# Cross attention of a two-layer decoder, head by head before and batch by batch after, with one score matrix per head in place of query and key

## The chip, the cores and the metric

The kernel runs on one core of one Trainium2 chip. The metric is the device time of one execution in microseconds (us), smaller is better. Before the change three runs gave 1217.04, 1221.61 and 1222.33 us, a median of 1221.61 us. All of it is one program on one core; its engines (TensorE, VectorE, ScalarE, GpSimd, and SyncE for the transfers) work from queues of their own and meet at semaphores.

## What is computed

`x` is 4 batches of 512 tokens of 128 numbers. Two decoder layers follow one another, each a self attention, a cross attention and a mixture of experts, each behind a layer norm and with a residual. The change concerns the second layer's cross attention (8 heads of 128, so an inner width of 1024). Its queries are the tokens; its keys and values are 77 context tokens and the 512 tokens themselves, 589 rows per batch:

```python
xn = layernorm(ctx) * gamma_media + beta_media
ln = layernorm(layernorm(x)) * gamma_lat + beta_lat
q  = ln @ Wq + bq
k, v = split(concatenate([xn, ln], axis=1) @ Wkv + bkv)     # 589 rows
sim  = (q * 128 ** -0.5) @ k.T                               # per batch and head: 512 x 589
out  = softmax(sim) @ v
x    = x + (out of all heads) @ Wo + bo
```

All of it is float32, and the products that feed a softmax are kept near float32 precision by splitting a factor into a high part (type fp32r) and the rest.

## The kernel before

The program is a row of stages with a barrier between them. In the order of time: `attn0` and `xattn0` and the first experts (lines up to 1084, until some 360 us), `attn1_project` (L1090, 361 to 397 us, and its transfers until 413 us), `attn1_heads` (L1199, 413 to 572 us), `attn1_out_latents` (L1383, 572 to 621 us), `xattn1_heads` (L1554, 621 to 1012 us), then the second experts until 1215 us.

`attn1_project` normalizes `x` (statistics on VectorE, `norm_rstd` on GpSimd, half of the tiles scaled by VectorE in L209 and half by ScalarE in L199), transposes it on TensorE (L226), makes queries, a convolution, keys and values, splits queries and keys into three bf16 parts (L258 to L282) and sends them through memory: SyncE stores the parts of batch 0, loads them back as stacks, then stores those of batches 1 to 3. GpSimd clears the stacks with large memsets beside this. The next stage's first scores wait for these loads, and SyncE only says so when it has got past its stores.

`attn1_out_latents` finishes the self attention, makes the latents `ln` and the context rows `xn`, and leaves four tensors: `kvT_high`, `kvT_low` (128 features by 590 columns per batch, the 589 rows and one of zeros) and `kv_high`, `kv_low` (the rows with the tokens on partitions). It also folds `Wv` and `Wo` of each head into one matrix `w_vo` (L1512) and sums the output bias (L1518), scales `Wq` (L1411) and splits the first head's `Wq` and `Wk` on GpSimd (`split_query_key`, L1541).

`xattn1_heads` works through 32 units, a unit being one head and one batch; the head is the outer loop, the batch the inner one, so four units share a head. TensorE's order is written out by hand in `body` (L1699). For a unit `u` it holds, in this order: scores of query tile 0, the query projection of `u+1`, turn (transposition) of tile 2 of unit `u-1`, the last two key tiles of the attended sum of `u-2`, scores of tile 1, turn of tile 3, the key projection of `u+1`, turn 4 (the context columns), scores of tile 2, the output of `u-2`, turn 0 of `u`, scores of tile 3, the first three key tiles of the attended sum of `u-1`, turn 1 of `u`.

- `three` (L1641 to L1643) is one product near float32: high by high, high by low, low by high, in three fp32r matmuls. `project_q` and `project_k` are one `three` of 512 columns each, `scores` one `three` of 512 columns and one plain float32 matmul of 77 columns for the context (L1660, recorded as two), `project_media` one `three` of 312 columns in one of four units. `turn` is four transpositions (L1676). `attend` is fifteen fp32r matmuls (L1686 to L1688) in bank 7, `output` one float32 matmul (L1696, recorded as two) in bank 7 as well.
- After a projection ScalarE writes the high part with the bias (L1769, L1774) and VectorE the low part (L1853). VectorE takes the maximum of a score tile over 589 columns (`maximum`, L1870), ScalarE the exponentials from the banks into `probs` (`exps`, L1788), VectorE the reciprocal (L1866), GpSimd multiplies `probs` by it (L1625). ScalarE copies the high part of each turned tile (L1799) and VectorE subtracts for the low part (L1879). ScalarE copies the attended sum (`take_attended`, L1808), and VectorE adds the output to `yT` (`add_output`, L1892), 32 times.
- GpSimd also sums the query's two parts (L1609) and splits the next head's weights.
- Score tiles take banks 0 and 1, or 2 and 3, in turn. A pair is free again when ScalarE has read it: `pe.wait_ge(sem["exp_done"], s - 1)`. Projections use bank 6, turned tiles banks 4 and 5.
- Heads 1 to 6 run in hardware loops (`Fori`), heads 0 and 7 are written out.

## Time and profile before

| | before |
|---|---|
| median of 3 runs | 1221.61 us |
| the profiled execution, its own time | 1217.16 us |
| its span in the profile | 1215.0 us |
| TensorE, VectorE, ScalarE, GpSimd busy | 85%, 77%, 63%, 27% of the span |
| mean clock granted to TensorE | 0.854 of full speed |

The span is what the profiler saw of the program; the 2.2 us between it and the execution's own time lie around it.
### The profile page before, as it was taken

How to read it: one execution, taken by the hardware profiler on the slowest of the kernel's cores; microseconds unless marked ns; L12 is line 12 of the kernel's file. 1: busy time of each engine (PE TensorE's matmuls, PEld its weight loads, DVE VectorE, ACT ScalarE, POOL GpSimd, SP SyncE). 2: the span in 40 equal slices, each digit the busy share in tenths (PEclk: the TensorE clock that was granted, in tenths of full speed). 3: DMA queues.
4: the chain of work that ended last, by engine and by line, in shares of the span. 5: the costliest groups of instructions: out<-in, count | busy, mean ns of one | idle time of the engine just before them, and what ended most of it. 6: DMA issues, size and time to landing. Idle time of an engine off the chain costs nothing. (4 is left out here: it accounts for less than half of the span.)

```text
span 1215.0 us, 19346 instructions
## 1 busy us (share of the span) xinstructions
PE 1036.3 (85%) x5390; PEld 767.5 (63%) x5390; DVE 939.7 (77%) x1785; ACT 771.0 (63%) x2009; POOL 322.5 (27%) x508
## 2 busy tenths in 40 slices
PE   6899997659974288886369999999999996699998
PEld 3566664547753255554357888888888885477775
DVE  5899998686879388888857777777777775788886
ACT  5999996454435299996236666666666663444443
POOL 5200001241115100002534334334343333311220
PEclk9655555878986599999569999999999997799999
DMA  9000000000001623300000000000000000000001
GB/s 351 17 1 1 1 1 1 0 1 1 0 1 26 110 31 29 39 0 0 1 1 1 1 1 0 0 0 0 0 0 0 1 1 1 1 1 0 0 0 35
DMA packets 17823, 19.84 MB, mean 16 GB/s; under 512 B 3131, under 2 KB 17007, under 8 KB 17391
## 3 DMA queue, kind: packets, MB, share of 16 engines
q1 hardware_dynamic: 17775, 19.27, 7.2%
q8 instruction: 22, 0.36, 0.1%
q14 instruction: 26, 0.21, 0.1%
HBM read 15.86 MB, written 3.41 MB: 16 GB/s over the span
## 5 line engine op out<-in xcount | busy, mean ns | idle before, releaser
L551 ACT ACTIVATE banks<-banks,a_minus_max 128x512 f32<-128x512 f32 x256 | 171.1, 1275 | 4.3 <-DVE a_minus_max L439 4.3
L439 DVE TENSOR_REDUCE a_minus_max<-banks 128x2 f32<-128x1024 f32 x128 | 156.2, 1224 | 18.6 <-PE banks L463 8.0
L1625 POOL TENSOR_SCALAR e_probs<-e_probs,e_inverse 128x589 f32<-128x589 f32 x128 | 97.5, 762 | 227.1 <-DVE e_inverse L1866 227.1
L551 ACT ACTIVATION_READ_ACCUMULATOR banks<-banks,a_minus_max 128x1 f32 x256 | 152.0, 823 | 0.0
L1788 ACT ACTIVATE e_probs<-banks,e_minus_max 128x589 f32<-128x589 f32 x128 | 95.8, 749 | 62.5 <-DVE e_minus_max L1870 62.5
L1369 ACT ACTIVATE dh_probs<-banks,dh_minus_max 128x256 f32<-128x256 f32 x256 | 118.0, 478 | 5.7 <-DVE dh_minus_max L1335 4.2
L1879 DVE TENSOR_TENSOR e_turned_low<-banks,e_turned_high 128x512 fp32r<-128x512 f32 x128 | 88.3, 691 | 32.9 <-ACT e_turned_high L1799 30.4
L1335 DVE TENSOR_REDUCE dh_minus_max<-banks 128x1024 f32 (+1 forms) x64 | 78.1, 1222 | 37.1 <-PE banks L1261 35.3
L463 PE MATMUL banks<-a_k_high,a_head_high 32*128 32x512 f32 x256 | 98.4, 770 | 4.8 <-ACT banks L551 2.5
L1870 DVE TENSOR_REDUCE e_minus_max<-banks 128x1 f32<-128x589 f32 x128 | 97.6, 763 | 4.0 <-PE banks L1660 3.9
L1676 PE MATMUL banks<-k_ident,e_probs 128*128 128x128 f32 (+1 forms) x640 | 95.8, 273 | 1.0 <-DVE e_turned_low L1879 0.9
L1676 PEld LDWEIGHTS banks<-k_ident,e_probs 128*128 128x128 f32 (+1 forms) x640 | 78.9, 144 | 26.4 <-issue 12.1
L1020 ACT ACTIVATE f_gated<-banks 128x512 f32<-128x512 f32 x64 | 38.2, 597 | 77.6 <-PE banks L954 77.6
L1799 ACT CAST e_turned_high<-banks 128x512 fp32r<-128x512 f32 x128 | 74.5, 584 | 19.2 <-PE banks L1676 18.5
L463 PE MATMUL banks<-a_k_high,a_head_low 32*128 32x512 f32 x256 | 78.3, 611 | 0.0
L463 PE MATMUL banks<-a_k_low,a_head_high 32*128 32x512 f32 x256 | 78.3, 611 | 0.0
L1261 PE MATMUL banks<-d_k_stack,d_q_stack 96*128 (+1 forms) x256 | 41.8, 286 | 42.4 <-ACT dh_probs L1369 23.1
L1261 PEld LDWEIGHTS banks<-d_k_stack,d_q_stack 96*128 (+1 forms) x256 | 22.7, 99 | 78.3 <-issue 47.9
L463 PEld LDWEIGHTS banks<-a_k_high,a_head_high 32*128 32x128 f32 x256 | 36.0, 277 | 56.6 <-ACT banks L551 45.1
L1686 PE MATMUL banks<-e_turned_high,l1b_kv_high 128*128 128x512 f32 (+1 forms) x160 | 68.7, 429 | 1.3 <-DVE l1a_attended L1892 1.3
L1273 PE MATMUL banks<-k_ident,dh_probs 128*128 128x128 f32 x512 | 68.5, 277 | 1.4 <-DVE dh_probsT L1311 0.8
L1056 DVE TENSOR_TENSOR f_gated<-f_gated,banks 128x512 f32<-128x512 f32 x64 | 44.1, 689 | 30.2 <-PE banks L954 24.0
(353 smaller groups left out, 2873.9 us busy)
## 6 DMA issues: line engine op xcount, KB each, us to landing
k_w<-in_w SPq DMA_DIRECT2D x1, 3280.0 KB, 21.6
d_q_stack<-split_scratch SPq DMA_DIRECT2D x24, 128.0 KB
k_w<-in_w SPq DMA_DIRECT2D x1, 2048.0 KB, 14.3
k_w<-in_w SPq DMA_DIRECT2D x1, 1992.0 KB, 9.8
split_scratch<-d_split_parts SPq DMA_DIRECT2D x4, 384.0 KB, 5.7
d_k_stack<-split_scratch SPq DMA_DIRECT2D x24, 64.0 KB
k_x<-in_x SPq DMA_DIRECT2D x4, 256.0 KB, 3.8
out<-k_x SPq DMA_DIRECT2D x4, 256.0 KB, 2.5
```

The lines of the kernel that those rows point to most:

```text
L439: dve.tensor_reduce(minus_max[:, i, :], k.ps[:, 2 * slot:2 * slot + 2, :], AX_X, ALU.max, negate=True).then_inc(sem["max_ready"], 1)
L463: done = pe.matmul(k.ps[:, 2 * slot + side, :], high[rows, b, j, at], keys[rows, b, :], start=first, stop=last)
L551: last = act.activation(k.ps[:, 2 * slot + side, :], k.ps[:, 2 * slot + side, :], ACT.Exp, bias=minus_max[:, i, side:side + 1], accum_out= ...
L1335: dve.tensor_reduce(minus_max[:, bass.ds(n, 1), :].rearrange("p a q -> p (a q)"), scores_of(i), AX_X, ALU.max, negate=True).then_inc(max_r ...
L1369: last = act.activation(probs[:, i % 4, q, :], scores_of(i)[:, q, :], ACT.Exp, bias=minus_max[:, bass.ds(n, 1), q:q + 1] .rearrange("p a q ...
L1625: pool.tensor_scalar(at, at, inverse[:, q:q + 1], 1.0, ALU.mult, ALU.mult).then_inc(sem["normed"], 1)
L1676: last = pe.transpose(out, src, k.ident[:, :])
L1686: pe.matmul(k.ps[:, 7, :], kv[0], pt[0], start=(i == 0), stop=False)
L1788: act.activation(probs[:, (b % 2) * QT + q, :], pair(q)[:, 0:KV], ACT.Exp, bias=minus_max[:, q:q + 1], accum_out=exp_sum[:, q:q + 1]).then ...
L1799: act.copy(turned_high[:, b % 2, 0:QT, q * P:(q + 1) * P], k.ps[:, bank, :].rearrange("p (i t) -> p i t", t=P)).then_inc(sem["t_high"], 1)
L1870: dve.tensor_reduce(minus_max[:, q:q + 1], pair(q)[:, 0:KV], AX_X, ALU.max, negate=True).then_inc(sem["max_ready"], 1)
L1879: dve.tensor_tensor(turned_low[:, b % 2, 0:QT, at], k.ps[:, bank, :].rearrange("p (i t) -> p i t", t=P), turned_high[:, b % 2, 0:QT, at], ...
```

## The change

The score matrix of a head is folded: `sim = ln (Wq Wk^T) kv^T / sqrt(128)` and bias terms, so a projection with one matrix per head takes the place of the query and the key projection, and `kvT_high` and `kvT_low` serve as keys as they are, context columns included. The terms of the bias that are constant along a row of the scores are kept per token and head in `row_shift`. Everything is computed with its sign turned, so the row's maximum becomes a minimum.

1. `attn1_project` gets the fold: TensorE begins the stage with 16 float32 matmuls of 128 columns (8 for `Wq Wk^T`, 8 for `w_vo`), 24 of one column for biases and one small product; ScalarE evacuates them with six operations ahead of its normalization; GpSimd starts with two small operations more and ends with copies and differences of `score_w` (two groups of 512 columns) and biases. TensorE waits for all six evacuations before it transposes batch 3.
2. `attn1_out_latents` loses the `w_vo` fold, the bias sum, the scaling of `Wq` and `split_query_key`. It gets, once all context rows are split, four `three`-like products of 8 rows by 512 columns, four ScalarE operations, sixteen small transpositions and one VectorE copy, for `row_shift`.
3. `xattn1_heads` loops over batches outside and heads inside, `u = 8 b + h`, and is written out in full, without hardware loops. One projection per unit is left. A score tile is two `three` of 294 and 296 columns, the first ending at a bank's border and the second beginning there. VectorE's pass over a tile subtracts the row term, writes 589 columns into `probs` and accumulates the minimum; the exponentials run in `probs` in place, and the banks of a tile are free when VectorE's pass is over. The attended sum shares bank 6 with the projection, so the projection of `u+1` waits for `take_attended(u-2)`. All of `attend(u-2)` is in unit `u`'s body. The outputs of a batch's eight heads accumulate in bank 7, and VectorE takes them once per batch. GpSimd keeps the 128 multiplications of `probs` alone.
4. The weights lie in three tensors instead of one, and the transfer of the parts c and d is split in two.

The core of the diff:

```diff
-        def pair(q):
-            return k.ps[:, 2 * (q % 2):2 * (q % 2) + 2, :].rearrange("p a t -> p (a t)")
+        FIRST = 294
+        STARTS = (S - FIRST, 3 * S - FIRST)
+        flat = k.ps[:, 0:4, :].rearrange("p a t -> p (a t)")
+        TURN, PROJECT, ATTEND, OUT = 4, 6, 6, 7
...
+            def project_q(u):
+                b, at = u // XH, slice(u % XH * D, (u % XH + 1) * D)
+                if u >= 3:
+                    pe.wait_ge(sem["attn_ready"], u - 2)
+                three(k.ps[:, PROJECT, :], k.score_w[:, 0, at], k.score_w[:, 1, at], k.kvT_high[:, b, 0:S],
                       k.kvT_low[:, b, 0:S]).then_inc(sem["q_done"], 1)
...
+            def scores(u, q):
+                s, b, v, t = 4 * u + q, u // XH, u % 2, slice(q * P, (q + 1) * P)
+                if q == 0:
+                    pe.wait_ge(sem["q_low"], u + 1)
+                if s >= 2:
+                    pe.wait_ge(sem["max_ready"], s - 1)
+                start = STARTS[s % 2]
+                for at in (slice(0, FIRST), slice(FIRST, KV + 1)):
+                    last = three(flat[:, start + at.start:start + at.stop], qT[:, v, 0, t], qT[:, v, 1, t],
+                                 k.kvT_high[:, b, at], k.kvT_low[:, b, at])
+                last.then_inc(sem["scored"], 1)
...
+                pe.matmul(k.ps[:, OUT, :], k.w_vo[:, h, :], attn[:, u % 2, :], start=(h == 0),
+                          stop=(h == XH - 1)).then_inc(sem["out_done"], 1)
+
+            pe.wait_ge(k.kv_ready, 2 * B + 1)
+            project_q(0)
+            for u in range(U + 2):
+                now, before, two_before = u < U, 1 <= u <= U, 2 <= u
+                if now:
+                    scores(u, 0)
+                if two_before:
+                    attend(u - 2, 0, SPLIT)
+                if before:
+                    turn(u - 1, 2)
+                if now:
+                    scores(u, 1)
+                if before:
+                    turn(u - 1, 3)
+                if two_before:
+                    attend(u - 2, SPLIT, KT)
+                if now:
+                    scores(u, 2)
+                if before:
+                    turn(u - 1, 4)
+                if u + 1 < U:
+                    project_q(u + 1)
+                if now:
+                    turn(u, 0)
+                    scores(u, 3)
+                if two_before:
+                    output(u - 2)
+                if now:
+                    turn(u, 1)
...
+                act.activation(at, at, ACT.Exp, bias=minus_max[:, q:q + 1], scale=-1.0,
+                               accum_out=exp_sum[:, q:q + 1]).then_inc(sem["exp_done"], 1)
...
-                dve.tensor_reduce(minus_max[:, q:q + 1], pair(q)[:, 0:KV], AX_X, ALU.max,
-                                  negate=True).then_inc(sem["max_ready"], 1)
+                dve.tensor_scalar(probs[:, s % 8, :], flat[:, start:start + KV],
+                                  k.row_shift[:, b * QT + q, h:h + 1], None, ALU.subtract, ALU.min,
+                                  accum_out=minus_max[:, q:q + 1]).then_inc(sem["max_ready"], 1)
```

ScalarE's order in a unit is: high part of turn 1 of `u-1`, exponentials 3 of `u-1`, exponentials 0, high parts 2 and 3 of `u-1`, exponentials 1, `take_attended(u-2)`, high part 4, high part of the projection of `u+1`, high part 0, exponentials 2. VectorE's is: low part 1 of `u-1`, minimum 0, reciprocals 3 of `u-1` and 0, low part 2, minimum 1, low part 3, reciprocal 1, minimum 2, low part 4, low part of the projection, low part 0, reciprocal 2, minimum 3.

The fold in `attn1_project`, and its evacuation:

```diff
+            for bank, left, right in ((4, "e_qT", "e_kT"), (6, "e_vT", "e_o")):
+                for g in range(2):
+                    for j in range(4):
+                        h = slice((4 * g + j) * D, (4 * g + j + 1) * D)
+                        last = pe.matmul(k.ps[:, bank + g, j * D:(j + 1) * D], weight(k, left)[:, h],
+                                         weight(k, right)[:, h], start=True, stop=True)
+                    last.then_inc(folded, 1)
...
+            for g in range(2):
+                act.wait_ge(folded, g + 1)
+                act.mul(score_w[:, 4 * g * D:4 * (g + 1) * D], k.ps[:, 4 + g, :], -score_scale).then_inc(fold_taken, 1)
...
+            act.wait_ge(folded, 5)
+            act.copy(biases[:, :], k.ps[:, 3, 0:2 * XH + 1]).then_inc(fold_taken, 1)
+            act.mul(k.pair_bias[:, :], k.ps[0:XH, 3, P:P + 1], score_scale).then_inc(fold_taken, 1)
             norm_scalar(act, n, k.x)
...
+            pool.wait_ge(fold_taken, 6)
+            for g in range(2):
+                at = slice(4 * g * D, 4 * (g + 1) * D)
+                pool.tensor_copy(k.score_w[:, 0, at], score_w[:, at]).then_inc(score_high, 1)
+                pool.wait_ge(score_high, g + 1)
+                pool.tensor_tensor(k.score_w[:, 1, at], score_w[:, at], k.score_w[:, 0, at], ALU.subtract)
```

And the row term in `attn1_out_latents`:

```diff
+            pe.wait_ge(sem["media_low"], B)
+            for b in range(B):
+                pe.wait_ge(sem["low"], b + 1)
+                out = k.ps[0:XH, 4 + b % 2, :]
+                if b >= 2:
+                    pe.wait_ge(sem["shift_taken"], b - 1)
+                pe.matmul(out, k.key_bias[:, 0, :], k.kvT_high[:, b, 0:S], start=True, stop=False)
+                pe.matmul(out, k.key_bias[:, 0, :], k.kvT_low[:, b, 0:S], start=False, stop=False)
+                pe.matmul(out, k.key_bias[:, 1, :], k.kvT_high[:, b, 0:S], start=False,
+                          stop=True).then_inc(sem["shift_done"], 1)
```

## Rows read from the trace of the kernel before

**Rows 1.** By stretch, busy us: PE, PEld, DVE, ACT, POOL; then PEclk, DMA share, GB/s.

```profile
400.00:413.00 13.00, 0.00 (x0) 0.00 (x0) 0.00 (x0) 0.00 (x0) 0.00 (x0) 0.50 0.78 126
572.00:621.00 49.00, 19.68 (x100) 18.17 (x100) 42.62 (x158) 13.90 (x34) 28.25 (x44) 0.58 0.00 1
629.00:650.00 21.00, 18.18 (x84) 14.31 (x85) 12.37 (x24) 11.58 (x25) 7.32 (x9) 0.87 0.01 2
650.00:700.00 50.00, 50.00 (x276) 41.03 (x275) 37.60 (x69) 32.60 (x69) 19.94 (x27) 1.00 0.00 1
```

**Rows 2.** Timeline (start, us, engine, line), TensorE through one unit of the heads.

```profile
740.85 0.48 PE L1641 MATMUL banks<-e_kT,e_qT 128*128 128x512 f32 x1
741.16 0.40 PE L1642 MATMUL banks<-e_kT,e_qT 128*128 128x512 f32 x1
...
741.62 0.34 PE L1660 MATMUL banks<-k_w 128*128 x2
...
741.76 0.48 PE L1686 MATMUL banks<-e_turned_high,l1b_kv_high 128*128 128x512 f32 x1
...
743.95 0.60 PE L1676 MATMUL banks<-k_ident,e_probs 128*128 128x128 f32 x4
...
745.22 0.47 PE L1641 MATMUL banks<-l1b_kvT_high,l1b_wq 128*128 128x512 f32 x1
...
751.15 1.07 PE L1696 MATMUL banks<-k_w,e_wo 128*128 128x512 f32 x2
752.06 0.60 PE L1676 MATMUL banks<-k_ident,e_probs 128*128 128x128 f32 x4
...
752.41 0.48 PE L1641 MATMUL banks<-e_kT,e_qT 128*128 128x512 f32 x1
```

**Rows 3.** Timeline, TensorE: the projection of the media keys, 312 columns.

```profile
670.28 0.31 PE L1642 MATMUL banks<-l1b_kvT_low,l1b_wk 128*128 128x312 f32 x1
670.43 0.31 PE L1643 MATMUL banks<-l1b_kvT_high,l1b_wk 128*128 128x312 f32 x1
```

**Rows 4.** Groups by line, 636 to 1000 us: busy, mean ns, idle before.

```profile
L1870 DVE TENSOR_REDUCE e_minus_max<-banks 128x1 f32<-128x589 f32 x126 | 96.1, 763 | 0.0
...
L1788 ACT ACTIVATE e_probs<-banks,e_minus_max 128x589 f32<-128x589 f32 x127 | 95.1, 749 | 62.5 <-DVE e_minus_max L1870 62.5
...
L1879 DVE TENSOR_TENSOR e_turned_low<-banks,e_turned_high 128x512 fp32r<-128x512 f32 x125 | 86.4, 691 | 31.1 <-ACT e_turned_high L1799 28.5
...
L1799 ACT CAST e_turned_high<-banks 128x512 fp32r<-128x512 f32 x125 | 72.8, 583 | 18.8 <-PE banks L1676 18.1
```

**Rows 5.** The heads' first projection, first scores, steady output, last sum: timeline.

```profile
621.07 0.76 PE L1641 MATMUL banks<-l1b_kvT_high,l1b_wq 128*128 128x512 f32 x1 [0.58 <-PEq L1384]
...
629.54 0.77 PE L1641 MATMUL banks<-e_kT,e_qT 128*128 128x512 f32 x1 [0.75 <-issue]
...
995.59 1.07 PE L1696 MATMUL banks<-k_w,e_wo 128*128 128x512 f32 x2
...
1011.07 0.69 DVE L1892 TENSOR_TENSOR l1a_attended<-l1a_attended,banks 128x512 f32<-128x512 f32 x1 [5.67 <-PE banks L1696]
```

**Rows 6.** The output projection's line: count, duration ns, first and last start.

```profile
L1696 PE MATMUL banks<-k_w,e_wo x64: 592/615/697, 657.6 to 1010.4; 128*128 128x512 f32 x64
```

**Rows 7.** Groups by line and shape, 355 to 400 us (the projection stage).

```profile
L209 DVE TENSOR_SCALAR d_norm_normed<-k_x,d_norm_mean_var,d_norm_rstd 128x128 f32<-128x128 f32 x8 | 10.5, 2032 | 0.0
...
L1141 DVE TENSOR_SCALAR d_split_full<-banks,k_cols 128x512 f32<-128x512 f32 x4 | 3.0, 744 | 0.0
...
L277 DVE TENSOR_TENSOR d_split_rest<-d_split_full,d_split_parts 128x256 f32<-128x256 f32 x4 | 1.7, 415 | 0.0
```

**Rows 8.** Groups by line and shape, 614 to 621 us (before the heads).

```profile
L1482 DVE TENSOR_TENSOR l1b_kv_low<-e_media_normed,l1b_kv_high 77x128 fp32r<-77x128 f32 x4 | 3.1, 764 | 0.0
...
L1512 PE MATMUL banks<-k_w 128*128 128x128 f32 x16 | 2.6, 331 | 0.0
L1518 PE MATMUL banks<-k_cols,k_w 128*128 128x1 f32 x16 | 1.9, 248 | 0.0
```

More of the change, by code:

```diff
@@ L54 @@
 W_COLS = _n
+WEIGHT_PARTS = {"abc": (0, COLS["d_q"][0]), "de": (COLS["d_q"][0], COLS["f_gate"][0]),
+                "f": (COLS["f_gate"][0], W_COLS)}
+WEIGHT_PART = {x: part for part in WEIGHT_PARTS for x in part}
 COL = {}
@@ L311, in load_weights @@
 def load_weights(sp, k, name, lo, hi):
-    sp.dma_start(k.w[:, lo:hi], k.w_dram[:, lo:hi]).then_inc(k.w_loaded[name], 16)
+    part = WEIGHT_PART[name[0]]
+    start = WEIGHT_PARTS[part][0]
+    sp.dma_start(k.w[part][:, lo - start:hi - start], k.w_dram[:, lo:hi]).then_inc(k.w_loaded[name], 16)
 GROUPS, PER_GROUP = 4, 4
@@ L1657, in scores @@
-            def scores(s, h, b, q):
-                v, t = b % 2, slice(q * P, (q + 1) * P)
-                three(pair(q)[:, 0:S], qT[:, v, 0, t], qT[:, v, 1, t], kT[:, v, 0, :], kT[:, v, 1, :])
-                pe.matmul(pair(q)[:, S:KV], q_full[:, v, t],
-                          media_kT[:, bass.ds(h % 2, 1), b, 0:C].rearrange("p a c -> p (a c)"), start=True,
-                          stop=True).then_inc(sem["scored"], 1)
-            def turn(u, b, q, free):
+            def project_q(u):
[3 more added lines that the diff above has]
+                three(k.ps[:, PROJECT, :], k.score_w[:, 0, at], k.score_w[:, 1, at], k.kvT_high[:, b, 0:S],
+                      k.kvT_low[:, b, 0:S]).then_inc(sem["q_done"], 1)
@@ L1666, in turn @@
+            def turn(u, q):
                 use = 5 * u + q
-                bank = 4 + (b + q) % 2
+                bank = TURN + use % 2
                 pe.wait_ge(sem["normed"], 4 * u + min(q, QT - 1) + 1)
-                if free:
+                if use >= 2:
                     pe.wait_ge(sem["t_low"], use - 1)
@@ new lines, in _ @@
+            high_q(0)
+            for u in range(U + 2):
+                now, before, two_before = u < U, 1 <= u <= U, 2 <= u
+                if before:
+                    high_turned(u - 1, 1)
+                    exps(u - 1, 3)
+                if now:
+                    exps(u, 0)
+                if before:
+                    high_turned(u - 1, 2)
+                    high_turned(u - 1, 3)
+                if now:
+                    exps(u, 1)
+                if two_before:
+                    take_attended(u - 2)
+                if before:
+                    high_turned(u - 1, 4)
+                if u + 1 < U:
+                    high_q(u + 1)
+                if now:
+                    high_turned(u, 0)
+                    exps(u, 2)
@@ L1862, in invert, with low_q @@
[L1862 removed]
+            def low_q(u):
+                h = u % XH
+                dve.wait_ge(sem["q_high"], u + 1)
+                dve.scalar_tensor_tensor(qT[:, u % 2, 1, :], k.ps[:, PROJECT, :], k.query_bias[:, h:h + 1],
+                                         qT[:, u % 2, 0, :], ALU.add, ALU.subtract).then_inc(sem["q_low"], 1)
+            def invert(u, q):
+                s = 4 * u + q
                 dve.wait_ge(sem["exp_done"], s + 1)
[L1864 removed]
+                if u >= 1:
@@ new lines, in _ @@
+            low_q(0)
+            for u in range(U + 2):
+                now, before = u < U, 1 <= u <= U
+                if before:
+                    low_turned(u - 1, 1)
+                if u >= 3 and (u - 3) % XH == XH - 1:
+                    take_output((u - 3) // XH)
+                if now:
+                    maximum(u, 0)
+                if before:
+                    invert(u - 1, 3)
+                if now:
+                    invert(u, 0)
+                if before:
+                    low_turned(u - 1, 2)
+                if now:
+                    maximum(u, 1)
+                if before:
+                    low_turned(u - 1, 3)
+                if now:
+                    invert(u, 1)
+                if now:
+                    maximum(u, 2)
+                if before:
+                    low_turned(u - 1, 4)
+                if u + 1 < U:
+                    low_q(u + 1)
+                if now:
+                    low_turned(u, 0)
+                    invert(u, 2)
+                    maximum(u, 3)
@@ L2013, in decoder @@
         k.x = m.sb("x", [P, T, D])
-        k.w = m.sb("w", [P, W_COLS])
+        k.w = {part: m.sb("w_" + part, [P, hi - lo]) for part, (lo, hi) in WEIGHT_PARTS.items() if part != "abc"}
         k.cols = m.sb("cols", [P, N_COL])
```

440 lines of the change are left out of this document (125 added, 315 removed).

## The prediction, made before the changed kernel had run

> **What bounds the kernel now.** I read the stretches first, then TensorE's timeline through one unit of the heads, then the groups by line for the other engines. By stretch [rows 1] the cross attention heads are the part where TensorE has no gap: from 650 us its recorded time is the whole 50 us at the full clock, while VectorE has 37.6, ScalarE 32.6 and GpSimd 19.9 of 50. The stages before it are of another kind: between 572 and 621 us TensorE has 19.7 of 49 us at a mean clock of 0.58, and from 400 to 413 us no engine computes at all, transfers alone run. So in the heads a matmul removed is time removed, and around them only what stands in a chain of waits counts.
>
> The unit from 740.85 to 752.41 us is 11.56 us long [rows 2]. What its starts say: a fp32r matmul of 512 columns takes 0.23 us behind another (741.16 to 741.62 are two), 0.31 where a plain float32 one stood before it (740.85 to 741.16), so the switch costs 0.08. The two context matmuls take 0.14 (741.62 to 741.76). Nine matmuls of the attended sum take 2.19 (741.76 to 743.95), the output 0.91 (751.15 to 752.06), a turned tile 0.35 (752.06 to 752.41). The 29 distances between the first output and that at 995.59 us [rows 5, 6] are (995.59 - 657.6) / 29 = 11.65 us each, a little more than the unit shown, as one unit in four also projects the media keys.
>
> **The change part by part. TensorE in a unit.** The key projection goes: 0.31 + 0.46 = 0.77. A score tile was 0.31 + 0.46 + 0.14 = 0.91 and becomes six matmuls of 294 and 296 columns. The nearest row is the projection of 312 columns, where one start follows the other by 0.15 us (670.28 to 670.43) [rows 3]; 17 columns fewer at 2.4 GHz are 0.007, so 0.145 each, 0.87 for six, and 0.08 more in the three tiles that follow a turned tile. Four tiles: 3.72, where the four before took 3.65 (the one behind the attended sum has no switch). The attended sum's first nine now follow fp32r scores: 0.09 less. Turned tiles, the other projection and the output stay. 11.56 - 0.77 + 0.07 - 0.09 = 10.77, say 10.8 us. Bounds for the 294 columns: 0.123 (their columns at 2.4 GHz alone) and 0.19, if each waited for a full record of a weight load; I take the value of the 312-column row. The 29 distances become 29 x 10.8 less the 0.8 of a projection that the last unit lacks: 312.4 us for 338.0, a gain of 25.6.
>
> **Does TensorE wait in the new order?** I set the unit's start at 0 and walk it: scores 0 until 0.95, attended sum to 3.0, turn 2 to 3.4, scores 1 to 4.35, turn 3 to 4.7, the rest of the sum to 6.2, scores 2 to 7.05, turn 4 to 7.4, projection to 8.2, turn 0, scores 3, output to 10.4, turn 1. VectorE loses a low part and an addition of 0.7 each per unit, ScalarE a copy of the same size, GpSimd 1.3: each has more air than before. A pair of banks is now free after VectorE's pass, one engine earlier, so scores never wait. The place with least air is the projection: it shares its bank with the attended sum and waits for ScalarE's copy of it, and that stands behind the exponentials of tile 1, they behind VectorE's pass over tile 1, and that behind the low part of turn 2. In numbers [rows 4]: turn 2 is there at 3.7, high part 0.58, low part 0.69, so VectorE is free at 4.9; then the pass (p), exponentials 0.75, copy about 0.6, and 0.15 for the handovers: ready at 6.4 + p, due at 7.4. With the reduce's 0.763 [rows 4] that leaves 0.2 us. But the new pass has a pointer scalar and an output as wide as its input: VectorE's TENSOR_SCALAR from a bank with such a scalar took 0.744 for 512 columns, the difference of two tensors 0.691 [rows 4, 7], so 0.05 on top, p = 0.82. Nothing of before shows what an accumulator costs VectorE beside a written tile; from below nothing, from above a second pass, 1.5. I take 0.82 to 0.95, which the place just holds, and add 0.05 us per unit, 1.6 in all, for waits that I don't see. Behind a waiting projection stand turn 0, scores 3 and the output, so such a wait is lost in full.
>
> The Trainium skill, page "VectorE: DVE Perf Modes", section "Two Vector instructions with no wait between them", says that an operation that also writes out its accumulator is two instructions, the second a read of the accumulator. No VectorE row here has it. By it the value would reach ScalarE some 0.1 us after the pass, and the 0.2 us of air would be half gone or all gone; it speaks for the first rival below, not for another sum.
>
> **The way in.** Before, the first projection starts at 621.07 and the first scores at 629.54, with three projections in a row, each waiting for both other engines [rows 5]. After, one projection and its two parts stand there, 2.6 us. But it starts later: the fold and bias sum (4.5 us, largely beside the last differences [rows 8]) go, and 1.5 us of weight splitting leave GpSimd's path, while twelve matmuls of 512 columns come that wait for the last context rows, at about 618 us. At half clock they are 0.43 each, 5.1, and evacuation, transposition and copy 1.6: first projection at 624.7, scores at 627.4, 2.1 earlier (bounds: 4 earlier if the clock is up, 0 if not and the copies queue). From first scores to first output it took 28.1 us at a mean clock of 0.87 until 650 [rows 1, 5, 6]. After, unit 0 has neither sum nor output nor three turns, unit 1 no sum; 7.3 us each with the slow clock at first, and the output stands 9.5 into unit 2: 24.1, a gain of 4.0 (1 to 6).
>
> **The way out.** From the output at 995.59 to the end of the last sum at 1011.76 (0.69 behind 1011.07) it is 16.2 us [rows 5]. After: output and turn 1.3, attended sum of the last but one with three turns 5.0, its copy and output 1.5, the last sum 3.5, copy, output and VectorE 2.8: 14.0, a gain of 2.2 (0 to 4).
>
> **The fold in the projection stage.** TensorE is idle there for the first 6 us. 16 matmuls of 128 columns are 32 records, twice the 2.6 us of L1512, 25 of a single column 50 records at 0.12, 6 us [rows 8], all at a better clock than there would be: 11 to 13 us, until 373 or 374 us. ScalarE's normalization waits for all of it, some 10 us. What hides that is L209: VectorE's half of the same normalization takes 10.5 us for eight small tiles, until 377.5 us, because GpSimd's memsets run beside it [rows 7]. ScalarE is done at about 378 and its later copies at 382; the queries' parts need VectorE at 381 and the first keys at 384. So 0 to 1 us. GpSimd's copies and differences of `score_w` then run from 383 to 388, beside VectorE's differences L277 and L282 of two SBUF tensors. L1482, such a difference of 128 columns beside a GpSimd difference, took 0.764 us on average, where L277 of 256 columns took 0.415 alone [rows 7, 8]; four such ones before the first store at some 0.5 each are 2 us. The store moves SyncE's chain, and the next stage waits for that through the idle 400 to 413 us [rows 1]. I take 2 us lost (0 to 5). If the memsets' cover were gone, the fold would cost up to 8. The split transfer and the three weight tensors cost nothing: same bytes, over long before.
>
> **Sum.** 25.6 + 2.1 + 4.0 + 2.2 - 2.0 - 1.6 = 30.3 us. The profiled execution took 1217.16 us, of which 1215.0 are the span: 1186.9. That execution stands 4.5 us under the median of the three runs, 1221.61; 30.3 from the median would be 1191. The runs scatter by 5 us, and I say 1188.
>
> **Rivals.**
> (1) VectorE's pass is long, and the projection waits for it. For it: 0.1 to 0.2 us of air, and a form that no row shows. Against: the three other engines keep much air in sum. From p = 1.0 on each 0.1 costs 32 x 0.1 = 3.2 us; p = 1.4 gives 1188 + 13 = 1201. Chance 0.15, 1198 to 1210.
> (2) Slower: the weight loads set the pace of the 24 short score matmuls of a unit. A load's record spans 0.19 us, more than 0.145. The place is the score tile, six loads in a row. The gain of 30 us is 0.95 per unit, or 0.04 for each of the 24: at a distance of 0.185 nothing is left, and at 0.23, the pace of the 512-column ones, it is 24 x 0.085 x 32 = 65 lost, 1253. Against it: 0.15 in the 312-column row, with a load in each, though only three in a row [rows 3]. Chance 0.04.
> The Trainium skill, page "TensorE: Matmul & The Clock Gate", section "LDWEIGHTS (loading the stationary operand)", puts a load at its columns over 1.2 GHz, 107 ns for 128. By it loads never bind at 0.145, and the row of 0.15 agrees.
> (3) It does not do what it says, because the written-out streams, no longer in loops, wait for their instructions: 0.3 to 0.9 us per unit, 10 to 30 us, 1198 to 1217. Against: the self attention of the first layer and the experts' outer parts are written out as well and show no such gaps. Chance 0.04.
> The forecast, 1178 to 1198: 0.73. Below 1178, if the way in and the fold cost less than said: 0.04.
>
> **Range and chances.** 1178 to 1208 holds the forecast, most of (1) and half of (3), some 0.87; the bounds of the ways in and out and of the fold lie in it. A measurement tells this kernel from no change from about 0.5% on, 6 us. Faster by more: 0.92 (forecast, below, (1), most of (3)). Within: 0.04. Slower: 0.04, which is (2).
>
> **What would show it.** A unit of 10.8 us between two outputs, starts of the 294-column matmuls 0.145 apart; VectorE's pass under 0.95 us; no idle row of TensorE ahead of the projection; the heads from about 625 to 974 us plus what the projection stage loses; first scores of the next stage's self attention about 2 us after 413. Wrong would make it a projection that waits for ScalarE, a clock under 1.00 within the heads, or L209 no longer long beside the memsets.

## The result, and the profile after

The changed kernel took 1177.16 us (median; 1173.19 to 1177.52), the kernel before beside it 1219.59: ratio 0.9644, 95% interval 0.9611 to 0.9678. A ratio sets a version's runs against runs of the kernel before taken beside them; differences in us are between medians, and under some 5 us they say nothing by themselves. The changed kernel is faster by 42 us where the prediction's parts added up to 30.3, and it lies 0.8 us below the range. The profiled executions differ by 43.97: 1217.16 and 1173.19 us, spans 1215.0 and 1171.4. Code that is the same in both does not take the same time in each execution: the first VectorE row of the projection stage stood between 360.8 and 366.3 us in the traces of this study, behind code that no kernel here changes. So parts are compared by distances within the trace, and whole kernels by medians and ratios.

The heads by stretch, columns as in [rows 1]:
```profile
626.00:650.00 24.00, 21.89 (x128) 19.49 (x128) 16.48 (x43) 15.04 (x32) 7.21 (x10) 0.87 0.00 1
650.00:700.00 50.00, 50.00 (x308) 43.20 (x307) 36.09 (x86) 34.49 (x71) 14.87 (x20) 1.00 0.00 1
```
TensorE is still the only engine without a gap, at the full clock. The timeline of TensorE, one unit (the match of [rows 2]):
```profile
719.27 0.60 PE L1670 MATMUL banks<-k_ident,e_probs 128*128 128x128 f32 x4
719.62 0.38 PE L1636 MATMUL banks<-l1b_kvT_high,e_qT 128*128 128x294 f32 x1
719.84 0.30 PE L1637 MATMUL banks<-l1b_kvT_low,e_qT 128*128 128x294 f32 x1
...
722.36 0.30 PE L1636 MATMUL banks<-l1b_kvT_high,e_qT 128*128 128x294 f32 x1
...
723.17 0.60 PE L1670 MATMUL banks<-k_ident,e_probs 128*77 128x128 f32 x4
723.52 0.48 PE L1636 MATMUL banks<-l1b_kvT_high,l1a_score_w 128*128 128x512 f32 x1
...
725.56 1.02 PE L1693 MATMUL banks<-e_attn,k_w_de 128*128 128x512 f32 x2
726.42 0.60 PE L1670 MATMUL banks<-k_ident,e_probs 128*128 128x128 f32 x4
...
729.74 0.60 PE L1670 MATMUL banks<-k_ident,e_probs 128*128 128x128 f32 x4
```
From turn 2 to turn 2 (719.27 to 729.74) it is 10.47 us. The 29 distances between outputs are 303.7 us (652.03 to 955.75); 28 of them are full units, 10.50 us on average, and the last one lacks a projection. Before, 28 full ones were 11.69 on average. Of the 1.2 between, the key projection is 0.77 [rows 2], the media keys 0.12 (12.04 us for 11.57, in one unit of four), the four score tiles 0.17 (3.65 to 3.48), the attended sum 0.09 and the output 0.05. The six matmuls of score tile 2 take 0.81 (722.36 to 723.17), 0.135 each; the output takes 0.86.

VectorE's pass, ScalarE's exponentials, the low and high parts of a turned tile; 636 to 960 us, groups by line (the match of [rows 4]):
```profile
L1804 DVE TENSOR_SCALAR_CACHE_REDUCE e_probs<-banks,l1b_row_shift 128x589 f32<-128x589 f32 x124 | 102.4, 826 | 8.6 <-PE banks L1638 8.2
L1738 ACT ACTIVATE e_probs<-e_probs,e_minus_max 128x589 f32<-128x589 f32 x125 | 98.9, 791 | 33.9 <-DVE e_probs L1804 33.9
...
L1804 DVE DVE_READ_ACCUMULATOR e_probs<-banks,l1b_row_shift 128x1 f32 x124 | 10.2, 82 | 0.0
```
The pass is 0.826 and, as a second instruction, the read of its accumulator, 0.082. The exponentials, now from SBUF, take 0.791 where those from the banks took 0.749 [rows 4].

How near the forecast's narrow place is, ScalarE, same unit:
```profile
721.99 0.79 ACT L1738 ACTIVATE e_probs<-e_probs,e_minus_max 128x589 f32<-128x589 f32 x1 [0.24 <-DVE e_probs L1804]
722.68 0.19 ACT L1738 ACTIVATION_READ_ACCUMULATOR e_probs<-e_probs,e_minus_max 128x1 f32 x1
722.78 0.57 ACT L1757 COPY e_attn<-banks 128x512 f32<-128x512 f32 x1
```
The copy of the attended sum ends at 723.35, and the projection that waits for it starts at 723.52: 0.17 us of air. It stands 0.35 behind the turn of the context columns (723.17), 0.36 on average.

The way in. Rows of the kernel before, then of the one after (first VectorE instruction of the stage, output projection of the self attention, latents' transposes), timelines:
```profile
572.12 1.75 DVE L1438 RECIPROCAL e_inverse<-l1a_exp_sum 128x256 f32<-128x256 f32 x1 [0.33 <-PEq L1199]
...
584.26 6.66 PE L1496 MATMUL banks<-k_w,e_wide 128*128 128x128 f32 x32 [2.94 <-DVE e_wide L1450]
...
612.71 3.67 PE L226 MATMUL banks<-k_ident,e_latent_normed 128*128 128x128 f32 x16 [8.00 <-DVE e_latent_normed L1470]
```
```profile
574.65 1.75 DVE L1491 RECIPROCAL e_inverse<-l1a_exp_sum 128x256 f32<-128x256 f32 x1 [0.31 <-PEq L1258]
...
585.99 3.84 PE L1549 MATMUL banks<-k_w_de,e_wide 128*128 128x128 f32 x32 [2.12 <-DVE e_wide L1503]
...
610.07 3.67 PE L230 MATMUL banks<-k_ident,e_latent_normed 128*128 128x128 f32 x16 [8.00 <-DVE e_latent_normed L1523]
...
617.19 0.59 PE L1566 MATMUL banks<-l1b_kvT_high,l1a_key_bias 128*8 128x512 f32 x1 [3.45 <-DVE l1b_kvT_low L1532]
...
624.09 0.48 PE L1636 MATMUL banks<-l1b_kvT_high,l1a_score_w 128*128 128x512 f32 x1 [0.66 <-PEq L1443]
...
626.59 0.61 PE L1636 MATMUL banks<-l1b_kvT_high,e_qT 128*128 128x294 f32 x1 [1.56 <-DVE e_qT L1787]
```
From the stage's first VectorE row to the latents it was 40.59 us and is 35.42; from there to the first scores 16.83 and 16.52. The 43.6 us between the spans, part by part: 29 steady distances 34.2 (337.95 to 303.72), way in 5.5, first scores to first output 2.7 (28.1 to 25.4), from the output of the last unit but two to the next stage 2.3 (16.5 to 14.2), the stages behind it 1.4, in which no kernel here differs (200.1 to 203.3 us in the traces); against it 1.5 lost in the projection stage, 0.5 ahead of it and 0.5 in the self attention.

### The profile page after: what moved, and what is told of

It reads as the page before. It is cut to its first block and busy times, and to the rows that moved or that the text cites. A ratio compares the mean times of both kernels' runs of the same rounds, so it can differ in the third digit from the quotient of the medians.

```text
span 1171.4 us, 18366 instructions
## 1 busy us (share of the span) xinstructions
PE 1006.2 (86%) x5476; PEld 757.6 (65%) x5476; DVE 906.2 (77%) x1853; ACT 762.4 (65%) x1977; POOL 274.4 (23%) x444
## 5 line engine op out<-in xcount | busy, mean ns | idle before, releaser
L1738 ACT ACTIVATE e_probs<-e_probs,e_minus_max 128x589 f32<-128x589 f32 x128 | 101.3, 791 | 38.4 <-DVE e_probs L1804 38.4
L1804 DVE TENSOR_SCALAR_CACHE_REDUCE e_probs<-banks,l1b_row_shift 128x589 f32<-128x589 f32 x128 | 105.7, 826 | 10.5 <-PE banks L1638 10.1
L1636 PE MATMUL banks<-l1b_kvT_high,e_qT 128*128 128x294 f32 (+1 forms) x256 | 85.7, 335 | 1.6 <-DVE e_qT L1787 1.6
L1637 PE MATMUL banks<-l1b_kvT_low,e_qT 128*128 128x294 f32 (+1 forms) x256 | 77.4, 302 | 0.0
L1638 PE MATMUL banks<-l1b_kvT_high,e_qT 128*128 128x294 f32 (+1 forms) x256 | 77.1, 301 | 0.0
## 6 DMA issues: line engine op xcount, KB each, us to landing
k_w_f<-in_w SPq DMA_DIRECT2D x1, 3280.0 KB, 21.5
k_w_de<-in_w SPq DMA_DIRECT2D x1, 2048.0 KB, 14.2
```

The source lines that it names most:

```text
L1636: pe.matmul(out, high, m_high, start=True, stop=False)
L1637: pe.matmul(out, high, m_low, start=False, stop=False)
L1738: act.activation(at, at, ACT.Exp, bias=minus_max[:, q:q + 1], scale=-1.0, accum_out=exp_sum[:, q:q + 1]).then_inc(sem["exp_done"], 1)
L1804: dve.tensor_scalar(probs[:, s % 8, :], flat[:, start:start + KV], k.row_shift[:, b * QT + q, h:h + 1], None, ALU.subtract, ALU.min, accum ...
```

## The experiments

Each is an edit of the changed kernel, whose median is 1177.2 (ratio 0.9644).

**What a projection costs.**
```diff
+ three(k.ps[:, PROJECT, :], k.score_w[:, 0, at], k.score_w[:, 1, at], ...)
  three(k.ps[:, PROJECT, :], k.score_w[:, 0, at], k.score_w[:, 1, at], ...).then_inc(sem["q_done"], 1)
```

> The changed kernel with the head projection done twice into the same bank, so three 512-column fp32r matmuls more per unit (the output is the same). Prices what the removed key projection cost TensorE. Theory 1, TensorE alone sets the unit: three such matmuls behind one of their kind are 3 x 0.23 = 0.69 us, 32 units: +22, about 1199. Theory 2, a chain through VectorE and ScalarE sets the unit and TensorE has hidden air: under +11, below 1188.

1199.14, ratio 0.9826 (0.979 to 0.9863): +22.0 for the 22.1 of theory 1. In its trace a projection follows the other after 11.19 us for 10.49. Work added to TensorE in the heads is paid in full, so the key projection was worth what its matmuls took.

**The pieces of a score tile.**
```diff
- FIRST = 294
- STARTS = (S - FIRST, 3 * S - FIRST)
+ FIRST = S
+ STARTS = (0, 2 * S)
```

> The score tile in pieces of 512 and 78 columns that start at bank borders, in place of 294 and 296 across a border: same columns, same six matmuls, same banks. Theory 1, a fp32r matmul costs its columns at 2.4 GHz and 14 ns more: six cost 0.82 us as before, no change, 1175 to 1179. Theory 2, a narrow fp32r matmul is not cheaper than plain float32 of the kernel before, whose two records of 77 columns took 0.14: 12 x (0.14 - 0.046) x 32 = +36, about 1213.

1198.65, ratio 0.9835 (0.9806 to 0.9864): +21.5, between the two, and a unit of 11.27 us for 10.49. TensorE's timeline in that run, and the weight loads at the same place:
```profile
721.51 0.20 PE L1636 MATMUL banks<-l1b_kvT_high,e_qT 128*128 128x78 f32 x1
721.55 0.27 PE L1637 MATMUL banks<-l1b_kvT_low,e_qT 128*128 128x78 f32 x1
721.65 0.28 PE L1638 MATMUL banks<-l1b_kvT_high,e_qT 128*128 128x78 f32 x1
721.76 0.64 PE L1670 MATMUL banks<-k_ident,e_probs 128*77 128x128 f32 x4
...
724.34 1.11 PE L1693 MATMUL banks<-e_attn,k_w_de 128*128 128x512 f32 x2
725.28 0.60 PE L1670 MATMUL banks<-k_ident,e_probs 128*128 128x128 f32 x4
```
```profile
721.51 0.19 PEld L1637 LDWEIGHTS banks<-l1b_kvT_low,e_qT 128*128 128x128 f32 x1
721.62 0.19 PEld L1638 LDWEIGHTS banks<-l1b_kvT_high,e_qT 128*128 128x128 f32 x1
721.73 0.44 PEld L1670 LDWEIGHTS banks<-k_ident,e_probs 128*77 128x77 f32 x4
```
The first narrow matmul takes 0.04, as its columns would have it; behind it one follows the other by 0.10 to 0.11, though 78 columns at 2.4 GHz are 0.03. That is the distance of two weight loads (721.51, 721.62, 721.73): the second rival's mechanism exists, with its price at 0.11 and not at the 0.19 that a load's record spans. Pieces of 294 and 296 columns (0.135) lie just above it, so no load shows. The Trainium skill, page "TensorE: Matmul & The Clock Gate", section "LDWEIGHTS (loading the stationary operand)", puts a load at its columns over 1.2 GHz, 107 ns for 128 columns; the loads 0.11 apart in this trace agree. What comes behind a narrow matmul pays as well: the turn 0.40 for 0.35, the output 0.94 for 0.86. In the kernel before, each score tile ended in 77 columns of plain float32 and its output took 0.91 [rows 2]. So the even split across the bank border is worth 21 us against 512 and 78.

**VectorE's pass in two instructions**, for all four tiles, then for tile 1 alone.
```diff
- dve.tensor_scalar(probs[...], flat[...], k.row_shift[...], None, ALU.subtract, ALU.min, accum_out=minus_max[...])
+ dve.tensor_scalar(probs[...], flat[...], k.row_shift[...], None, ALU.subtract).then_inc(sem["row_shifted"], 1)
+ dve.wait_ge(sem["row_shifted"], s + 1)
+ dve.tensor_reduce(minus_max[...], probs[...], AX_X, ALU.min)
```

> VectorE's pass split in two instructions: subtract the row term and write the tile, then the minimum over the written tile. Tests the first rival of the prediction. In the trace of the changed kernel the projection starts 0.17 us after ScalarE's copy of the attended sum is done (723.52 against 723.35). Theory 1, that place decides: the pass grows by some 0.65 to 0.75, 0.17 of it is hidden, 32 x 0.5 to 0.6: +16 to +19, about 1194, with an idle row ahead of the projection. Theory 2, the engines have air enough: under +4.

> The pass of VectorE in two instructions for tile 1 of each unit alone; for all four tiles it cost 51 us. In that trace the pair held VectorE 1.54 us (741.61 to 743.15) where the single pass held it 0.75 (721.13 to 721.88), 0.79 more. Theory 1, the first rival's place alone decides (pass over tile 1, exponentials, copy of the attended sum, projection), with 0.17 us of air: (0.79 - 0.17) x 32 = +20, 1197. Theory 2, the load of VectorE as a whole made the 51: a quarter of the extra load costs little, under +6.

All four: 1228.59, ratio 1.0073 (1.0047 to 1.0098), 0.7% above the kernel before. Tile 1 alone: 1197.68, ratio 0.9796 (0.975 to 0.9841). TensorE's waits from 650 to 950 us (waited for, us, times, longest), tile 1 alone and all four:
```profile
PE banks L1636 <- ACT e_attn L1757: 11.9, 27, 0.7
```
```profile
PE banks L1636 <- ACT e_attn L1757: 19.9, 25, 0.8
PE banks L1670 <- POOL e_probs L1630: 5.4, 14, 0.9
```
In the changed kernel this view has no row in this stretch. The projection in the run with tile 1 alone:
```profile
731.75 0.60 PE L1670 MATMUL banks<-k_ident,e_probs 128*77 128x128 f32 x4
732.77 0.50 PE L1636 MATMUL banks<-l1b_kvT_high,l1a_score_w 128*128 128x512 f32 x1 [0.42 <-ACT e_attn L1757]
```
For tile 1 theory 1 holds: +20.5 for the +20 worked out from the 0.17 us of air, and the idle row stands where it should. The projection starts 1.04 us behind the turn on average where it was 0.36, 0.68 more per unit. The view gives less, since an idle time begins only where the turn's record of 0.60 ends, 0.25 after its pace. For all four I had +16 to +19 and +51 came: 12.0 us per unit. The projection now stands 1.40 behind the turn, 1.03 more, and the turn of tile 3, which waits for GpSimd's normalizing, 0.58 behind the last matmul of its score tile for 0.14, 0.45 more: together the 1.5 by which the unit grew. VectorE is busy 258.0 of 300 us. Two of its four passes stand ahead of the projection's place, tiles 0 and 1, where I had counted one; that this and the load as a whole make the rest is argued. A price of one place times 32 holds only while the engine behind it has time to catch up.

**Outputs added in SBUF again.**
```diff
- ... start=(h == 0), stop=(h == XH - 1))
+ ... start=True, stop=True)
+ dve.tensor_tensor(k.yT[:, b, :], k.yT[:, b, :], k.ps[:, OUT, :], ALU.add)
```

> The output of each unit stands alone in its bank and VectorE adds it to the sum in SBUF, as before the change, 28 additions of 0.69 us more and four evacuations as now. Theory 1, free but for the narrow place: the addition stands ahead of the pass over tile 0, the exponentials of tile 0 end 0.7 later, the copy of the attended sum about 0.3 later, the projection waits 0.13 per unit: +4, range 0 to +8, 1177 to 1185. Theory 2, the one bank for the outputs was worth its whole VectorE time: 28 x 0.69 = +19.

1176.4, ratio 0.9655 (0.9625 to 0.9685): nothing. VectorE goes from 219.7 to 234.7 of 300 us and TensorE waits nowhere. A unit is 10.51 us for 10.49. Gathering the outputs in one bank brings no time in this order of work; my +4, from shifting the pass over tile 0 by 0.7, was too careful.

**One switch less.**
```diff
- if u + 1 < U: project_q(u + 1)
  if now: turn(u, 0)
+ if u + 1 < U: project_q(u + 1)
  if now: scores(u, 3)
```

> Turn 0 of a unit moved ahead of the next head projection, to stand right behind turn 4 of the unit before; ScalarE's and VectorE's parts of the two change places too. TensorE then goes once less per unit from plain float32 to fp32r, and the projection starts 0.35 later, so it has 0.5 us of air. Theory 1, TensorE alone sets the unit: 32 x 0.08 = -2.6, 1174.5. Theory 2, VectorE's low part of the query, now later, holds up the next unit's first scores: +0 to +10.

1177.76, ratio 0.9651 (0.9601 to 0.97): nothing, and the trace, which could show 0.08 per unit, has 10.48 us for 10.49. Both theories fall. TensorE in that run:
```profile
727.71 1.03 PE L1670 MATMUL banks<-k_ident,e_probs 128*77 128x128 f32 x8
728.50 0.48 PE L1636 MATMUL banks<-l1b_kvT_high,l1a_score_w 128*128 128x512 f32 x1
```
Two turns in a row take 0.79, two apart 0.35 each: the joint costs 0.09, the switch that it saves 0.08. That the second group's loads have no long matmul left to hide behind would fit the pieces of 78 columns; it is argued, no run takes it apart.

**GpSimd's work put back ahead of the heads.**
```diff
+ pool.tensor_scalar(old, old, 1.0, 1.0, ALU.mult, ALU.mult)      # 1024 columns, behind the media norms
...
+ pool.tensor_copy(...) x2, pool.tensor_tensor(..., ALU.subtract) x2   # 128 columns, behind the last rstd
```

> GpSimd's two pieces of work of the kernel before put back into the stage before the heads, on unused data: the scaling of 1024 columns behind the media norms, and two copies and two differences of 128 columns behind the last rstd. Before and after differ there by 5.2 us between the stage's first VectorE instruction and the latents' transposes. Theory 1, that work made them: scaling stretches VectorE's media norm (2.10 for 1.26), TensorE's pause grows from 2.1 to 2.9 us, L1549 runs at half clock again (6.7 for 3.8 us), and 1.5 for the splitting: +5.2, 1182. Theory 2, the clock does not hang on it: +1.5 from the splitting alone.

1177.36, ratio 0.9647 (0.9605 to 0.9689): by the medians nothing can be told. The stage itself can be read:
```profile
572.69 1.75 DVE L1502 RECIPROCAL e_inverse<-l1a_exp_sum 128x256 f32<-128x256 f32 x1 [0.31 <-PEq L1258]
...
582.12 2.35 DVE L213 TENSOR_SCALAR e_media_normed<-k_media,e_media_mean_var,e_media_rstd 77x128 f32<-77x128 f32 x4
...
585.12 6.23 PE L1560 MATMUL banks<-k_w_de,e_wide 128*128 128x128 f32 x32 [3.20 <-DVE e_wide L1514]
...
613.18 3.67 PE L230 MATMUL banks<-k_ident,e_latent_normed 128*128 128x128 f32 x16 [7.97 <-DVE e_latent_normed L1534]
```
To the latents it is 40.49 us, the 40.59 of before, with the rows of theory 1: VectorE's norm 2.35 for 1.26, TensorE's pause 3.20 for 2.12, the 32 records 6.23 for 3.84. But the profiled execution of the changed kernel was a lucky one. In the other traces with that stage as in the changed kernel the pause is the same, and the 32 records take longer, as here in the run with the outputs added:
```profile
583.86 5.26 PE L1549 MATMUL banks<-k_w_de,e_wide 128*128 128x128 f32 x32 [2.11 <-DVE e_wide L1503]
```
They took 5.2 to 5.5 there, and the stage 36.8 to 37.2. The granted clock over these records was 1.00 in the changed kernel's profile, 0.71 in the run above, 0.60 with the work put back and 0.55 before. So of the 5.2 us some 3.5 belong to the change and 1.6 to when the clock rose in one execution. Of the 3.5 the longer pause is 1.1 and the slower records 0.9, both behind the scaling; some 1.5 are left for the splitting.

**Without the row term.** A constant per row leaves a softmax as it is.
```diff
- the key bias sum in the fold, L1566 to L1574, L1593, L1538
- ... k.row_shift[:, b * QT + q, h:h + 1], None, ALU.subtract, ALU.min,
+ ... 0.0, None, ALU.add, ALU.min,
```

> The row term left out of fold, stage before the heads and VectorE's pass (a constant per row of the softmax, so the output stays the same): no key bias sum, no twelve matmuls and sixteen transposes for it. Prices what this part of the change cost on the way in. Theory 1, the whole of it stands on the path: the first projection needs the last low part of the context rows at 617.5 instead of the row term at 623.7: -5.5 to -6.5, about 1171. Theory 2, these matmuls also bring TensorE to the full clock for the heads, and without them the half clock lasts as much longer: -1 to -3.

1171.97, ratio 0.9585 (0.9544 to 0.9625): -5.2, at the edge of what medians tell; the intervals of the two ratios overlap. The trace decides: from the latents' transposes to the first scores it is 11.08 us for 16.52. Theory 1 holds, a little under its number, since the first projection now runs at half clock (its second matmul starts 0.56 behind the first, for 0.31). The first scores ran at half clock already (0.25 apart), behind 1.6 us in which TensorE stood still.

**How much air the others have.**
```diff
- last = three(flat[...], qT[:, v, 0, t], qT[:, v, 1, t], k.kvT_high[:, b, at], k.kvT_low[:, b, at])
+ pe.matmul(out, qT[:, v, 0, t], k.kvT_high[:, b, at], start=True, stop=False)
+ last = pe.matmul(out, qT[:, v, 1, t], k.kvT_high[:, b, at], start=False, stop=True)
```

> The product of the query's high part and the keys' low part left out of the scores (so they are coarser): eight short matmuls less per unit. Asks how much air the other engines have under TensorE. Theory 1, TensorE stays the bound: 8 x 0.136 x 32 = -35, 1142. Theory 2, the 0.17 us of air ahead of the projection is all there is: between turn 2 and the projection TensorE has 0.54 less to do, so the projection waits 0.37 per unit, and -35 + 12 = -23, about 1154, with an idle row ahead of the projection.

1157.39, ratio 0.9471 (0.9448 to 0.9494): -20. TensorE's waits, 650 to 950 us:
```profile
PE banks L1636 <- ACT e_attn L1758: 5.1, 28, 0.3
```
Theory 2: of 35 us removed from TensorE 15 come back. The projection in that run:
```profile
731.94 0.60 PE L1671 MATMUL banks<-k_ident,e_probs 128*77 128x128 f32 x4
732.81 0.50 PE L1636 MATMUL banks<-l1b_kvT_high,l1a_score_w 128*128 128x512 f32 x1 [0.28 <-ACT e_attn L1758]
```
It starts 0.78 us behind the turn on average, for 0.36: 0.42 per unit, 13 of the 15 us. The view gives 0.18, as it counts from the end of the turn's record. So the changed kernel stands close to the point where its other engines set the pace.

**The split behind the low parts.**
```diff
  pool.wait_ge(fold_taken, 6)
+ pool.wait_ge(s.low_ready, 2 * B)
```

> GpSimd's split of the folded query-key weights held back in the projection stage until VectorE has made its last low part, so that it runs in the time in which only transfers run. Between the stage's first norm and the first scores behind it lie 52.0 us before the change and 53.4 to 54.4 in the runs after. Theory 1, GpSimd beside VectorE's differences is what the fold costs there: back to 52.2 to 52.6, -1 to -2. Theory 2, it is the fold's hold on ScalarE and TensorE ahead of the stage's own work: nothing, 0.

1176.57, ratio 0.9632 (0.9611 to 0.9654): within the error. From the stage's first norm to the next stage's first scores it is 52.9 us (53.1 on average with the two runs below, up to 53.4) for 53.8 on average in the ten traces with the split in its old place (53.3 to 54.4) and 52.05 before: under half of the 1.7 us comes back. VectorE's first two differences of the queries' parts, in the changed kernel and in this run:
```profile
385.44 1.05 DVE L281 TENSOR_TENSOR d_split_rest<-d_split_full,d_split_parts 128x512 f32<-128x512 f32 x1
...
387.07 0.83 DVE L281 TENSOR_TENSOR d_split_rest<-d_split_full,d_split_parts 128x256 f32<-128x256 f32 x1
```
```profile
389.11 0.68 DVE L281 TENSOR_TENSOR d_split_rest<-d_split_full,d_split_parts 128x512 f32<-128x512 f32 x1
...
390.37 0.42 DVE L281 TENSOR_TENSOR d_split_rest<-d_split_full,d_split_parts 128x256 f32<-128x256 f32 x1
```
So theory 1's stretching was there, 0.8 us on VectorE, and is gone. Another 0.3 is theory 2's: VectorE reaches the first split of the queries 20.1 us after its first row of the stage in both, for 19.75 before. The rest, some 0.6, comes behind VectorE's last difference and stays open.

**Versions meant to beat both.** Without the row term, with the late split, and the first projection one stage earlier; then 56 idle transposes in TensorE's pauses on top.
```diff
+ pe.wait_ge(sem["low"], 1); pe.wait_ge(sem["media_low"], 1)
+ (three matmuls of the first projection into bank 4, its two parts at the ends of ScalarE's and VectorE's work)
```

> Without the row term as above, the split held back as above, and the first head projection with its two parts taken into the stage before the heads, where it waits for the first batch's context rows alone and runs beside the low parts of the others. A version meant to beat both. -5 for the row term, -1.5 for the split, and the first scores stand some 0.9 behind the last low part instead of 3.9: -2.5. Together -9, about 1168. If the late split or the early projection bring nothing, 1172.

> The kernel above with 56 idle transposes of the identity more in TensorE's pauses of the stage before the heads (32 ahead of the latents' transposes, 24 behind the first projection). What does the half clock at the start of the heads cost? In the trace of the changed kernel 18 short matmuls took 0.245 instead of 0.136 and two of 512 columns 0.43 instead of 0.23: 2.4 us. Theory 1, a busy TensorE keeps the full clock and all of that comes back: -2 to -3.5 against the kernel above. Theory 2, the pause between the stages drops the clock anyway, or the transposes delay what follows: 0 to +2.

1165.86, ratio 0.9536 (0.951 to 0.9563), and 1165.64, ratio 0.9541 (0.9511 to 0.9572). The first is 11 us faster than the changed kernel, where 9 were expected: the way from the latents to the first scores is 8.58 us for 16.52. By stretch, the first version, then the warm one, and the waits of the warm one from 620 to 646 us:
```profile
620.00:650.00 30.00, 25.22 (x153) 21.89 (x154) 21.53 (x57) 18.59 (x40) 10.41 (x13) 0.94 0.01 2
```
```profile
620.00:650.00 30.00, 27.27 (x172) 22.99 (x170) 21.73 (x57) 19.47 (x41) 9.64 (x13) 1.00 0.00 1
```
```profile
PE banks L1655 <- POOL e_probs L1615: 1.5, 4, 0.6
```
The warm heads start at the full clock, all short matmuls 0.136 apart. There was less to gain than the 2.4 us expected from the changed kernel, whose clock in this stretch is 0.86: in the first version 12 short matmuls run at half clock, 0.245 apart, which is 1.3 us. From the first scores to the first output the warm one takes 23.96 us for 24.72, and from the stage's first VectorE row to that output 69.1 for 70.1 (77.4 in the changed kernel): 1.0 us. The waits for GpSimd's normalizing are nearly the same in both, 1.5 and 1.3 us. The medians don't tell the two apart.

## Why the prediction came out as it did

**Direction and bound: right. The size: too small.** TensorE is the bound, nothing waits for instructions (no row of it in the heads), the projection does not wait. L209, now L213, took 10.5 us again and covered the fold: the last batch's transposes start 16.4 us after the stage's first row both times. The fold cost 1.5 in the profile and 1.3 to 2.4 in the other traces (2 said).

**The step that failed** is the length of the unit, a sum in which a term was mis-sized: 10.85 us with the waits that I added, 10.50 measured. Part by part: 24 short matmuls at 0.135 for 0.145, 0.24; the output 0.86 for 0.91, 0.05; the 0.05 of unseen waits and 0.03 of rounding. Attended sum (2.06 to 2.10), turns (0.35), projection (0.79 for 0.77) and the switch came out as said. 29 units make 10.2 of the 13.3 us that the sum missed (43.6 between the spans for 30.3).

How much of this could be read before? The 312-column row gave 0.15, less 0.007 for the columns: 0.143, which I wrote as 0.145. With the rounding to 10.8 and the unseen waits that is 0.13 per unit, 4 us added to the forecast on no row's account. Beyond that the rows of before say no less: 14 such distances of 312 columns average 0.150, and the 512-column ones of the attended sum 0.233, both 0.020 above their columns at 2.4 GHz. The 294 and 296 columns stand only 0.013 above theirs. No row of before shows that, and no run here says why. The run with two pieces and the one with the doubled projection show that such hundredths are paid in full.

The second is the way in, 5.5 for 2.1. Of the 3.4 that I missed, 1.6 is luck of the profiled execution, whose clock rose early. The rest is L1411, GpSimd's scaling of 1024 columns, which I left out because GpSimd was idle there. It ran beside VectorE's norm, lengthened TensorE's pause to 2.94 us from the 2.12 without it, and the next 32 records ran at a granted clock of 0.55. The run with the scaling and the splitting put back shows 3.5 us for both, of which the splitting's 1.5 stood in my sum. The shift block itself came as said: first scores 0.3 earlier counted from the latents, for 16.8 long.

First scores to first output gained 2.7 for 4.0. Unit 0 took 7.4 for 7.3; unit 1 took 8.7, with 1.5 us of waits ahead of its turned tiles, which I had not walked since they don't occur in the steady state. Way out: 2.3 for 2.2.

**The range.** The bound of 0.123 per short matmul stood in the text, and 24 x 0.022 x 32 = 17 us hang on it, yet the low end took nothing from it; I gave what lay below 1178 a chance of 0.04 and blamed it on the ways in. An end of 1171 followed from my own bounds. The miss of 0.8 us against the range is small enough that 0.143 in place of 0.145, 1.5 us, would have put the result inside; the unit would have been nearly as wrong.

**The rivals.** (1) did not happen, by the 0.17 us that the trace shows where the walk gave 0.2 without an accumulator. The read of the accumulator is there as the Trainium skill's page "VectorE: DVE Perf Modes", section "Two Vector instructions with no wait between them", has it, 82 ns. By the rival's price, 3.2 us per 0.1 from 1.0 on, a pass of 1.54 costs 17 us: near the truth for one tile (+20.5) and a third of it for all four (+51). (2) has a real mechanism, loads 0.11 apart, which my pieces miss by 0.03. (3) did not happen: TensorE has no wait of any kind between 652 and 950 us.

## What to carry to other kernels

Where one engine has no gap, sum its unit to the hundredth of a microsecond from means over many starts, round only the total, and add no wait that no row shows. A piece of a size that no row has keeps its bounds, and every uncertainty of a repeated term belongs in the range with its whole count: here that would have put the low end at 1171. Cut a moving operand so that each piece takes longer than the next weight load: the same columns in pieces of 512 and 78 cost 21 us more than 294 and 296. An idle engine's work is not free beside a chain: ask what it stretches, and what TensorE's clock does behind the longer pause. And one profile is no evidence for a microsecond or two in a stage where TensorE pauses: compare several.

## What the runs showed of the hardware that I had not expected

A fp32r matmul may write 294 columns at the end of one bank and the next 296 at the start of the following one, at 0.135 us each, and VectorE reads both in one pass of 589 (0.826 us). Behind one another, matmuls of 78 columns cost 0.11, the distance of their weight loads, where the first of three takes 0.04, and they slow what follows them by 0.05 to 0.08. Turned tiles back to back are slower (0.79) than apart (0.70). TensorE's clock at one and the same place of the program, behind the same pause of 2.1 us, differs between executions: 32 records took 3.84 in one and 5.2 to 5.5 in the others.
